# A three-layer transformer block: the entry starts on half the input, cosine and sine come from quarter tiles, and the experts' rounding copies are shared out anew

**Profile.** The page is one execution under the profiler, slowest core; times in us unless marked ns, Lnnn a source line. Parts: engine busy times, 40 slices in busy tenths (PEclk is TensorE's granted clock), DMA queues, the critical chain, the costliest instruction groups (busy, mean ns, idle before and its releaser), DMA issues.

```text
span 362.9 us, 7650 instructions; the slowest of 8 cores (357.8 to 362.9 us)
## 1 busy us (share of the span) xinstructions
PE 322.9 (89%) x2600; PEld 276.9 (76%) x2600; DVE 290.4 (80%) x786; ACT 237.1 (65%) x641; POOL 262.9 (72%) x407
## 2 busy tenths in 40 slices
PE   0577798899999999999998899799999999999996
PEld 0455576678788889898788798577778778989995
DVE  2886999995468999998879758978994646899885
ACT  1478698877975846441755757588887677656551
POOL 2853999998946899995346753478999744678792
PEclk9989699999999999999999999899999999999999
DMA  7910192001420000000000000000000000000000
GB/s 166 256 30 4 35 321 80 2 18 44 145 81 2 0 3 2 2 0 2 1 2 0 2 1 3 2 1 2 0 4 2 0 2 0 2 3 2 16 0 17
DMA packets 8327, 11.34 MB, mean 31 GB/s; under 512 B 1248, under 2 KB 5984, under 8 KB 8160
## 3 DMA queue, kind: packets, MB, share of 16 engines
q1 hardware_dynamic: 8288, 10.85, 10.2%
HBM read 10.59 MB, written 0.26 MB: 30 GB/s over the span
## 4 chain that ended last, share of the span: by engine, by line
PE 45%; DVE 27%; POOL 11%; ACT 9%; issue 5%; DMA 2%; SPq 0%; DVEq 0%; POOLq 0%
PE scores L902 6%; PE bank L902 5%; POOL G L571 5%; PE bank L933 4%; PE bank L1098 4%; DVE gated L1514 4%; PE transposes L1098 4%; PE scores L960 3%; POOL E L530 3%; DVE V L1510 3%; PE transposes L902 3%; PE transposes L974 3%; PE scores L1089 3%; PE bank L987 3%; DVE E L1401 2%
## 5 line engine op out<-in xcount | busy, mean ns | idle before, releaser
L593 POOL TENSOR_SCALAR gated<-V 128x256 fp32r<-128x256 f32 x128 | 63.6, 505 | 27.7 <-DVE V L1510 17.0
L571 POOL TENSOR_SCALAR G<-G,rinv 128x128 f32<-128x128 f32 (+1 forms) x128 | 67.1, 541 | 2.3 <-DVE rinv L1409 2.3
L530 POOL TENSOR_TENSOR E<-E 128x512 f32<-128x512 f32 x34 | 46.5, 1367 | 30.2 <-DVE E L1402 20.3
L726 ACT ACTIVATE G<-scores,negm 128x128 f32<-128x128 f32 (+1 forms) x128 | 52.0, 422 | 15.6 <-DVE negm L1415 15.3
L1514 DVE TENSOR_TENSOR gated<-V,gated 128x256 fp32r<-128x256 f32 x106 | 58.8, 560 | 0.6 <-POOL gated L593 0.6
L785 ACT ACTIVATE V<-scores,c_cols 128x256 f32<-128x256 f32 x86 | 39.9, 472 | 27.2 <-PE scores L902 26.1
L1510 DVE TENSOR_TENSOR V<-V,scores 128x256 f32<-128x256 f32 x124 | 50.2, 411 | 4.5 <-PE scores L1089 3.9
L1089 PE MATMUL scores<-gates,sel 128*128 128x256 f32 x124 | 36.4, 302 | 4.1 <-DVE V L1510 3.9
L974 PE MATMUL transposes<-c_identf,G 128*128 128x128 f32 x192 | 28.1, 285 | 5.2 <-POOL G L571 3.3
L1098 PE MATMUL transposes<-gated,hi_rew 128*128 128x256 f32 x124 | 32.7, 285 | 0.0
L1098 PE MATMUL bank<-gated,hi_rew 128*128 128x256 f32 x124 | 31.7, 289 | 0.1
(11 more groups left out here) (314 smaller groups left out, 1012.7 us busy)
## 6 DMA issues: line engine op xcount, KB each, us to landing
C<-in_rew SPq DMA_DIRECT2D x8, 256.0 KB, 5.8
E<-in_rew SPq DMA_DIRECT2D x4, 256.0 KB, 3.0
c_decay<-in_decay SPq DMA_DIRECT2D x1, 1024.0 KB, 7.7
G<-in_wq SPq DMA_DIRECT2D x1, 512.0 KB, 7.3
G<-in_wk SPq DMA_DIRECT2D x1, 512.0 KB, 7.9
G<-in_wv SPq DMA_DIRECT2D x1, 512.0 KB, 8.8
c_ow<-in_ow SPq DMA_DIRECT2D x1, 512.0 KB, 6.3
c_rwo<-in_rwo SPq DMA_DIRECT2D x1, 512.0 KB, 8.9
```

Source lines behind the costliest of these rows:

```text
L530: pool.tensor_tensor(dst, dst, swapped, ALU.add).then_inc(qk_rot.sem, 1)
L571: last = pool.tensor_scalar(w, w, rinv[:, n % NPB, q, h:h + 1], 1.0, ALU.mult, ALU.mult)
L593: pool.tensor_scalar(gated_hi[e % PAIRS], hsb[e % NH], 1.0, 1.0, ALU.mult, ALU.mult).then_inc(hi_out.sem, 1)
L726: last = act.activation(prob[:, u % NPB, h, a:b], S[u % 2][:, h, a:b], ACT.Exp, bias=negm[:, u % 2, q, h:h + 1], accum_out=rsum[:, u % NPB ...
```

**Starting point.**

| what | value |
|---|---|
| time, median of 3 runs | 363.89 us (363.48 to 364.06) |
| profiled execution | 364.81 us; span of its slowest core 362.9 us (cores 357.8 to 362.9) |
| busy over the span | PE 322.9 us (89%), DVE 290.4 (80%), POOL 262.9 (72%), ACT 237.1 (65%) |
| chain that ended last | PE 45%, DVE 27%, POOL 11%, ACT 9%, issue 5%, DMA 2% |
| granted TensorE clock of the slowest core | 0.980 |

**Computes.**

```python
x = x + 0.5 * ffn(layernorm(x))        # FFN0
x = x + retention(layernorm(x))        # RET
x = x + 0.5 * ffn(layernorm(x))        # FFN1, the same weights as FFN0

def ffn(x):                            # x: 256 tokens x 128 features, 16 sequences
    xn = rmsnorm(x) * gamma1
    q, k, v = xn @ q_w + q_b, xn @ k_w + k_b, xn @ v_w + v_b      # 16 heads of 64
    q, k = rope(q, theta), rope(k, theta)                         # cos/sin(position * theta)
    ctx = softmax(causal(q @ k.T / 8)) @ v
    attn_out = ctx @ o_w + o_b + xn
    an = rmsnorm(attn_out) * gamma2
    shared = gelu(an @ sh_w1 + sh_b1) @ sh_w2 + sh_b2
    gates = top3(softmax(an @ router_w + router_b))               # of 31 experts, dense
    h = gelu(an @ re_w1[e] + re_b1[e])                            # for all 31 experts e
    routed = sum_e gates[e] * (h @ re_w2[e] + re_b2[e])
    return shared + routed + an + attn_out
```

**Patch.** At the entry the first half of the input is loaded first and alone; the first weights come in two pieces, 384 columns first. Angles are made for 64 positions by VectorE alone, on tiles where each group of 32 partitions holds another quarter of the positions; one sine gives both functions, and eight matmuls with a selection matrix spread them to all partitions. Second half, values 4 to 7 and their copies move into units 0 to 2 of attention, as FFN1 has it. The low part of wv goes to GpSimd. In the experts ScalarE makes three of four high parts, three items behind the gelu, and GpSimd makes every third low part.

```diff
+HIGH_LAG = 3
-FIRST_COLS = 2 * P
+FIRST_COLS = 3 * P
+QUARTER = SEQ // 4
-LOW_POOL = STREAM[3::4] + RETAINING
+LOW_POOL = [FIRST_WEIGHTS[2]] + STREAM[3::4] + RETAINING
...
-        low_by_pool = lambda e: 12 < e < 44 and e % 6 == 3 or 44 <= e <= 54 and e % 2 == 0
+        high_by_act = lambda e: e % 4 != 3
+        low_by_pool = lambda e: e > 3 and e % 3 == 1
...
 # SyncE
+            sp.dma_start(xin[:, slots_of[0], :], x_v[:, slots_of[0], :]).then_inc(s_xin[0], 16)
             sp.dma_start(pos, ins["pos"]).then_inc(s_first, 16)
             sp.dma_start(W["cols"][:, :], ins["cols"]).then_inc(s_first, 16)
-            sp.dma_start(xin[:, :, :], x_v).then_inc(s_xin, 16)
-            sp.dma_start(raw["wq"], ins["wq"]).then_inc(s_weight["wq"], 16)
+            sp.dma_start(raw["wq"][:, 0:FIRST_COLS], ins["wq"][:, 0:FIRST_COLS]).then_inc(s_weight["wq"], 16)
             sp.dma_start(W["identf"][:, :], ins["identf"]).then_inc(s_identf, 16)
...
             sp.dma_start(raw["wv"], ins["wv"]).then_inc(s_weight["wv"], 16)
+            sp.dma_start(xin[:, slots_of[1], :], x_v[:, slots_of[1], :]).then_inc(s_xin[1], 16)
...
 # GpSimd
+            def low_part(layer, e):
+                if low_by_pool(e):
+                    pool.wait_ge(*high_done(layer, e))
+                    pool.tensor_tensor(gated_lo[e % PAIRS], hsb[e % NH], gated_hi[e % PAIRS].bitcast(F32), ALU.subtract)\
+                        .then_inc(lo_out_pool.sem, 1)
...
-                    high_part(layer, e)
+                    if not high_by_act(e):
+                        high_part(layer, e)
...
+                    if e >= HIGH_LAG:
+                        low_part(layer, e - HIGH_LAG)
...
+            rsqrt(FFN0, 0, 0)
+            low_weights(FIRST_WEIGHTS[2])
+            rsqrt(FFN0, 0, 1)
...
 # ScalarE
-                    if layer == FFN1 and u in (1, 2):
+                    if u in (1, 2):
                         values(layer, 2 * u + 2)
                         values(layer, 2 * u + 3)
...
+            def hidden_high(layer, e):
+                k = item(e)[1]
+                if not high_by_act(e):
+                    return
...
+                    act.wait_ge(hg_out.sem, hg_out.at(layer, routed(e) + 1))
+                if e >= PAIRS:
+                    act.wait_ge(ex_out.sem, ex_out.at(layer, ex_n(e - PAIRS)))
+                act.activation(gated_hi[e % PAIRS], hsb[e % NH], ACT.Copy).then_inc(hi_out_act.sem, 1)
...
                     hidden(layer, e)
+                    if e >= HIGH_LAG:
+                        hidden_high(layer, e - HIGH_LAG)
...
+            high_part(FFN0, 0, 0, col("g1"))
+            act.wait_ge(s_angle, N_ANGLES)
+            act.activation(waves, reduced, ACT.Sin).then_inc(s_sin, 1)
+            act.wait_ge(s_turned, 1)
+            act.activation(CS[:, :].rearrange("p (k b i) -> p b k i", k=2, b=4),
+                           SP2[:, :, 0:2 * QUARTER].rearrange("p b (k i) -> p b k i", k=2), ACT.Copy).then_inc(s_sin, 1)
             act.wait_ge(s_prep, N_PREPARED)
             biased(FFN0, 0)
...
+            high_weights(FIRST_WEIGHTS[2])
             biased(FFN0, 1)
...
 # TensorE
-            for g in range(CB):
-                transposed(FFN0, 0, g)
+            transposed(FFN0, 0, 0)
+            pe.wait_ge(s_spread, 16)
+            pe.wait_ge(s_sin, 2)
+            for b in range(4):
+                rows = slice(b * 32, (b + 1) * 32)
+                for k in range(2):
+                    last = pe.matmul(SP2[:, b, k * QUARTER:(k + 1) * QUARTER], to_pairs[rows, k * P:(k + 1) * P],
+                                     waves[rows, k * QUARTER:(k + 1) * QUARTER], start=True, stop=True)
...
             pair(FFN0, 0)
-            split(FFN0, 0, 1)
             pair(FFN0, 1)
+            pe.wait_ge(*qk_read(FFN0, 0))
+            pair(FFN0, 2)
...
-            scores(FFN0, 0)
-            for j in range(2 * GT, 2 * TT):
-                pe.wait_ge(v_out.sem, v_out.at(FFN0, j - 3))
-                values(FFN0, j)
...
 # VectorE
+            dve.wait_ge(s_xin[0], 16)
+            variance(FFN0, xin, 0)
+            turned(dve.tensor_scalar(ang, pos, col("theta"), None, ALU.mult))
...
+            normalised(FFN0, xin, 0)
...
+            low_part(FFN0, 0, 0, col("g1"))
+            dve.wait_ge(s_xin[1], 16)
+            variance(FFN0, xin, 1)
             dve.wait_ge(s_sin, 3)
             rotate(FFN0, 0)
+            normalised(FFN0, xin, 1)
             low_weights(FIRST_WEIGHTS[3])
             rotate(FFN0, 1)
             low_weights(FIRST_WEIGHTS[4])
```

More of the change, by code:

```diff
@@ L82 @@
     "identf": (P, P), "g1row": (P, P), "g2row": (P, P), "obrow": (P, P),
-    "cols": (P, 100), "rbrow": (P, SLOT),
+    "cols": (P, 99), "rbrow": (P, SLOT),
 }
@@ L118 @@
 HIGH_ORDER = FIRST_WEIGHTS + SMALL_WEIGHTS + STREAM + RETAINING
-LOW_POOL = STREAM[3::4] + RETAINING
-LOW_DVE = FIRST_WEIGHTS + SMALL_WEIGHTS + [p for p in STREAM if p not in LOW_POOL]
+LOW_POOL = [FIRST_WEIGHTS[2]] + STREAM[3::4] + RETAINING
+LOW_DVE = FIRST_WEIGHTS[:2] + FIRST_WEIGHTS[3:] + SMALL_WEIGHTS + [p for p in STREAM if p not in LOW_POOL]
 OUT_AT = UNITS - QKS - 1
@@ L176 @@
 TURNS = float(np.float32(1 / (2 * np.pi)))
-N_ANGLES = 11
-N_BIAS_PARTS = N_ANGLES + 2
+N_BIAS_PARTS = 2
 N_PREPARED = 2
+N_ANGLES = 10
 def build(nc, x_in, ins, out):
@@ L205, in build @@
         LO = {n: sb("lo_" + n, (P, c), F32R) for n, c in SPLIT.items()}
-        cosT, sinT = sb("cosT", (P, SEQ)), sb("sinT", (P, SEQ))
+        CS = sb("CS", (P, 2 * SEQ))
+        cosT, sinT = CS[:, 0:SEQ], CS[:, SEQ:2 * SEQ]
         sel = sb("sel", (PARTS * SLOT, SLOT), F32R)
@@ L301, in v_ps @@
                 return (proj_ps[:, :], pt_ps[0])[j % 2] if j < 2 * GT else side_bank(RET_SIDES.index(("values", j)))
-            return ([four[2], four[3], pt_ps[0], pt_ps[1]] * 2 if layer == FFN0 else
-                    [four[0], four[1], four[2], pt_ps[0], pt_ps[1], ctx_ps[:, :], pt_ps[0], pt_ps[1]])[j]
+            return (four[0], four[1], four[2], pt_ps[0], pt_ps[1], ctx_ps[:, :], pt_ps[0], pt_ps[1])[j]
         def o_ps(layer, g):
@@ L334, in build @@
         s_first, s_identf, s_small, s_late = sem("s_first"), sem("s_identf"), sem("s_small"), sem("s_late")
-        s_weight = {n: sem("s_w_" + n) for n in ("wq", "wk", "wv", "small", "ret")}
+        s_weight = {n: sem("s_w_" + n) for n in ("wq", "wk", "wv", "wq_rest", "wk_rest", "small", "ret")}
         s_stream = [sem(f"s_stream{j}") for j in range(SLOTS)]
@@ L338, in build @@
         s_prep = sem("s_prep")
-        s_angle, s_cos, s_sin = sem("s_angle"), sem("s_cos"), sem("s_sin")
+        s_bias_part, s_angle, s_sin = sem("s_bias_part"), sem("s_angle"), sem("s_sin")
+        s_spread, s_turned = sem("s_spread"), sem("s_turned")
         s_ready = sem("s_ready")
         s_pool0 = sem("s_pool0")
-        s_xin = sem("s_xin")
+        s_xin = [sem(f"s_xin{g}") for g in range(CB)]
         s_out = sem("s_out")
@@ L379, in build @@
         gb_acc, hg_out = signal("gb_acc", CB * EXPERTS), signal("hg_out", CB * EXPERTS)
-        hi_out = signal("hi_out", ALL_ITEMS)
+        highs = [sum(high_by_act(e) == by for e in range(ALL_ITEMS)) for by in (False, True)]
+        hi_out, hi_out_act = signal("hi_out", highs[0]), signal("hi_out_act", highs[1])
         lows = [sum(low_by_pool(e) == by for e in range(ALL_ITEMS)) for by in (False, True)]
@@ L390, in qk_read, with high_done @@
             return signal_.sem, signal_.at(layer, sum(by_act(layer, n) == by for n in range(u + 1)))
+        def high_done(layer, e):
+            by = high_by_act(e)
+            signal_ = hi_out_act if by else hi_out
+            return signal_.sem, signal_.at(layer, sum(high_by_act(n) == by for n in range(e + 1)))
         def low_done(layer, e):
@@ L396, in low_done @@
             return signal_.sem, signal_.at(layer, sum(low_by_pool(n) == by for n in range(e + 1)))
[L399 to L402, removed]
+        halves = lambda ap: ap.rearrange("p (k i) -> p k i", k=2)
+        reduced, turn = N_[:, 0:2 * QUARTER], N_[:, 2 * QUARTER:4 * QUARTER]
+        ang, pos = N_[:, 4 * QUARTER:5 * QUARTER], N_[:, 5 * QUARTER:6 * QUARTER]
+        waves = N_[:, 6 * QUARTER:8 * QUARTER]
+        to_pairs = PT_all[:, 6 * P:8 * P]
         b2x = C[0:PARTS * SLOT, 0, 0:P]
@@ L508, in link @@
                 count[0] += 1
-                ins.then_inc(s_angle, 1)
-                pool.wait_ge(s_angle, count[0])
+                ins.then_inc(s_bias_part, 1)
+                pool.wait_ge(s_bias_part, count[0])
             def low_weights(piece):
@@ L612, in experts @@
                         rotated(RET, RET_ROTATED[e])
+                for e in range(ALL_ITEMS - HIGH_LAG, ALL_ITEMS):
+                    low_part(layer, e)
             def entered(layer):
@@ L754, in attention @@
                         router_exp(layer, 0)
-                    if layer == FFN1 and u in (1, 2):
+                    if u in (1, 2):
                         values(layer, 2 * u + 2)
```

(89 more changed lines are left out.)

61 lines of the change are left out of this document (19 added, 42 removed).

**Predicted.** It took the entry's chain of waits, later units paced by GpSimd and VectorE, and experts bound by VectorE and TensorE (first layer) or TensorE (last): 363.9 - 4 - 2.5 = 357.4 us, range 352.5 to 362.5.

**Outcome.** Change in run time: -0.51%.

The changed kernel took 362.00 us (median of 7 runs, 361.76 to 362.54) beside 363.93 us for the kernel before on the same chips: a ratio of 0.9949 (95% interval 0.9935 to 0.9964), 1.9 us less. 357.4 was forecast, so the direction was right and the size less than a third. The profiled execution took 362.23 us, its slowest core 360.4. Four executions of the kernel before on one of the chips, at 368 to 383 us with one die's cores at a lower granted clock, are left out of every figure.

The account below looks back on a forecast made before the run.

Parts of the forecast that it names:

- 4 from the entry: Entry: half the input first, narrower angle work and deferred second half return about 4 us, which later units should keep.
- 2.5 from the experts: Both expert layers: moving copies to ScalarE and subtractions to GpSimd gains 2 us in the first, 0.5 in the last.
- the 5 us of work a layer that VectorE loses: Experts: GpSimd does 20 instead of 11 subtractions, so VectorE loses 9 x 0.56 = 5 us a layer.
- That sum by busy shares: Experts: VectorE 24.30 and TensorE 23.34 of 25 us in the first, TensorE 28.53 of 30 in the last; 2 and 0.5 gained.
- way to the other side: Experts: ScalarE falls behind TensorE, late gelus lose 3 us a layer, time about 366; slower by over 0.2% had 0.09.
- the first exponentials at 24: Entry: first attention unit's exponentials near 24 us instead of 28.52, behind pair 3 and the second half's transposes.
- the 3.5 to 4 forecast: Entry: the first half of the input, first in the queue, estimated at 3.5 to 4 us.
- The subtraction of wv on GpSimd: Entry: GpSimd subtracts all 1,024 columns of wv, about 2.7 us, from 1.37 us for 512.
- The first scores were put near 19.5 us: Entry: first scores near 19.5 us, since the second half's square root and first pair's last addition follow GpSimd's wv subtraction.

**Why the prediction was wrong.**

Forecast was 357.4 us, 6.5 less: 4 from the entry and 2.5 from the experts. Measured were 362.0 us, 1.9 less. The main cause is the experts' new shares, which cost about 2.4 us instead of giving 2.5: with the old shares put back the kernel took 360.05 us, a ratio to the kernel before of 0.9884 against 0.9949 for the whole change. The rest, by the slowest core: the masks' earlier issue, alone in the kernel before, gave 1.3 us, and masks and entry together 1.16%, which leaves 2.9 us for the entry. That the three make 1.8 follows from this subtraction and proves nothing by itself. By the mean over all cores and runs they are 2.1 for the masks, 1.5 for the entry and a loss of 1.9 for the shares.

**The experts: the failed step.** The forecast counted the 5 us of work a layer that VectorE loses, and took 2 us and 0.5 us of it as gain because VectorE was full in the first expert layer and TensorE nearly so in the last. That sum by busy shares held roughly once the stage ran: from the second product of item 12 to the layer's result the first layer took 47.30 us instead of 48.72 (median of the cores), 1.4 less. In the last layer 0.1 to 0.3 us was gained as far as item 56, and 0.5 lost behind it. The sum left out the start of the stage, where order decides. Item 12's second product came 18.37 and 18.29 us after the first gelu, where the kernel before took 16.67 and 16.60: 1.7 us lost in each layer. With ScalarE's copies kept out of items 0 to 15 alone, these stretches were 17.15 and 17.04 us and the kernel took 359.80 us.

The copies act in two ways. ScalarE was busy 4.00 of the first 4.00 us behind the last layer's first gelu, with the early copies and without them, so every copy between two gelus pushes the later one back, to 0.67 us behind the other instead of 0.36; the first item's second product came 4.08 and 4.02 us after the first gelu instead of 3.47 and 3.41. That is 0.6 us of the 1.7, lost without any wait of a copy. Then one copy waited 1.87 us for VectorE's product of its own item, while a gelu that needed nothing from VectorE was queued behind it, and VectorE was itself waiting for TensorE; this and what follows make up the other 0.6 us of the 1.2 that come back without these copies. The 0.4 to 0.5 us that remain are put down to GpSimd's subtractions of items 4, 7 and 10, the one thing up to there that still differs from the old shares; TensorE waited 0.25 us for the first. Without the early subtractions but with the copies the stretches stayed at 18.37 and 18.33 us, so these count only once the copies are gone. GpSimd's last subtractions cost the end of the last layer 0.5 us, by the run without them.

The forecast's way to the other side was that ScalarE falls behind TensorE, the gelus come late and each layer loses 3 us. Late gelus were indeed the loss, but at the start of each layer alone, where ScalarE is full, and through order; over the two layers' windows ScalarE was busy 22.29 of 25 us and 24.15 of 30.

**The entry: size off, and read from one core.** 4 us were forecast: the first exponentials at 24 instead of 28.52 us, the latter from the chain of waits of the slowest core. In that execution of the kernel before, the eight cores started them at 24.45 to 28.41 us, 25.93 in the median. The slowest had its input at 8.03 us, where the first had it at 5.47, and a granted clock of 0.50 between 24.5 and 27.5 us. In the changed kernel they start at 25.30 to 26.76, 25.75 in the median. So the median core gained 0.2 us there, and 1.8 at the second unit's exponentials (30.79 instead of 32.59); the slowest core gained more, 26.76 instead of 28.41 and 31.95 instead of 35.06, since the cores now lie closer together. The half of the input lands at 2.8 to 3.0 us on every core, sooner than the 3.5 to 4 forecast, but VectorE first waits for the column constants, third in the queue now, until 5.56 us on the slowest core.

The subtraction of wv on GpSimd was priced well, 2.7 against 2.80 us. Two things behind it were missed. The first scores were put near 19.5 us and started at 20.94 to 23.79, 22.62 in the median, no sooner than before (21.92): TensorE's list has four value products between, which wait for wv. How long they take goes by the clock: from the same start they had the scores at 20.94 us on a core whose clock was granted at 1.00, and at 23.16 on one at 0.50. And VectorE's multiplication by the sine, running beside GpSimd's subtraction, took 2.85 us where such a one took 0.70 us on average in the kernel before; on the core with early scores the exponentials still came at 25.30, behind VectorE's list. With one line of ScalarE's list swapped so that wv is split 1.9 us sooner, the first exponentials came 1.8 us sooner on the median core, and the cores ended 1.4 us sooner in the mean of all runs (361.45 us measured, a ratio of 0.9919 against 0.9949, so 1.1 us less by the chip's slowest core). So most of what the entry gains is kept to the end; the entry itself had less.

**The masks: not in the sum.** The change also issues each unit's two mask matmuls ahead of TensorE's wait for the rotated pair, and the forecast has no term for it. Alone in the kernel before, it took 1.3 us off (362.53 us); taken out of the changed kernel, it cost 2.6 (364.91 us). By the average core the two agree better, 2.1 and 2.4 us. The slowest core stands 2.1 us above the mean with the masks moved alone and 1.5 in the kernel before beside it, but 1.8 with the masks taken out and 1.3 in the changed kernel. The last layer's attention is 62.05 to 62.23 us long from the second unit's exponentials to the first gelu in every kernel with the masks ahead, and 63.17 and 63.53 in the two without. The matmuls fill time in which TensorE had waited, and the chain through the units is then GpSimd's work alone.

**What to carry to other kernels.**

Work that moves to a less busy engine takes a place in that engine's list: ask what stands behind it there, whether it waits for something the others don't, and whether that engine is full just there, however idle it is on average. Balance the steady state by busy times, but price the first dozen items of a stage by order, and keep new work out of them. Before a mark on the slowest core is taken as the starting point of a sum, see where the other cores have it. Issue what depends on nothing ahead of the wait, and read every moved line of a diff for such a term.

**What the runs showed of the hardware.**

**A VectorE operation stretched by GpSimd.** Timeline of the changed kernel's entry, GpSimd (two rows) and VectorE: the 128x512 multiplication beside the 128x1024 subtraction.

```profile
15.12 2.80 POOL L529 TENSOR_TENSOR lo_wv<-G,hi_wv 128x1024 fp32r<-128x1024 f32 x1 [7.31 <-ACT hi_wv L695]
17.88 1.15 POOL L538 TENSOR_TENSOR rs<-wv,half_neg 128x2 f32<-128x2 f32 x1
...
15.62 2.85 DVE L1436 TENSOR_TENSOR E<-E,CS 128x512 f32<-128x512 f32 x1
19.06 0.60 DVE L1372 TENSOR_SCALAR N<-xin,mv,rs 128x128 f32<-128x128 f32 x2 [0.59 <-POOL rs L538]
```

It ends at 18.47, 0.55 us after the subtraction, and took 2.83 to 2.85 us on all eight cores. With wv split earlier it took 0.68, and the multiplication ahead of it, which then met the subtraction, 1.26 instead of 0.69; it ended 0.55 us after the subtraction as well. The Trainium skill's page "SBUF — State Buffer", section "SBUF: two separate sides", says that a GpSimd operation and a VectorE operation with two SBUF inputs share a pair of ports by an exclusive lock: whichever starts first has it for its whole instruction, and the other blocks. The rows agree: both multiplications have two SBUF inputs, started second, and end only behind the subtraction.

**TensorE's clock at the start of the last layer.** The time between the exponentials of its units 0 and 1 is 3.7, 5.1 to 5.3, or 6.4 to 6.5 us, by core, across the kernels traced. Windows of the kernel with the masks put back (stretch, length, busy us of PE, PEld, DVE, ACT, POOL, granted clock), core 1 with 3.70 us:

```profile
226.00:229.00 3.00, 1.56 (x16) 1.15 (x16) 3.00 (x6) 0.83 (x3) 1.30 (x1) 1.00 0.00 0
229.00:232.00 3.00, 2.91 (x22) 2.23 (x20) 3.00 (x10) 2.84 (x12) 0.63 (x1) 1.00 0.03 5
```

Core 5 with 6.48 us:

```profile
226.00:229.00 3.00, 0.93 (x6) 0.51 (x5) 3.00 (x6) 0.43 (x2) 1.30 (x1) 0.92 0.00 0
229.00:232.00 3.00, 3.00 (x17) 2.27 (x16) 2.85 (x8) 2.11 (x9) 0.00 (x0) 0.50 0.00 0
```

On core 5 the clock was granted at 0.50, the 1.2 GHz level, after TensorE had been little busy while VectorE normalised the second half; on core 1 it stayed at 2.4 GHz. Little activity alone does not tell the two apart. The kernel before has a core with 3.69 us that was as little busy (core 0):

```profile
226.00:229.00 3.00, 0.92 (x6) 0.42 (x5) 3.00 (x6) 0.38 (x3) 1.30 (x1) 1.00 0.00 0
229.00:232.00 3.00, 2.91 (x24) 2.37 (x23) 3.00 (x8) 2.89 (x11) 0.00 (x0) 1.00 0.00 0
```

In the executions of the kernel before, the changed one and the one with the masks back, TensorE's idle stretches ahead of unit 0's exponentials are the same on every core, 1.3 and 0.8 us, and the clock fell on some cores and not on others. Which ones stays open. The two cores with 6.48 us ended last, 363.5 and 363.9 us, where the median core ended at 360.2. They lay 1.4 to 1.6 us behind already at the exponentials of FFN0's unit 3 (41.14 and 41.43 us, median 39.79) and lost 2.8 us more here. Such a stall on some cores sets the time of the chip.
